# Weights' spectrum from sums and differences of lag pairs, plain fp32 products, and a new stage order in an autocorrelation kernel

## The chip, the cores and the metric

The kernel runs on one core of a Trainium2 chip. The metric is the device time of one execution in microseconds (us), lower is better. Engines: PE is TensorE (PEld its weight loads), DVE VectorE, ACT ScalarE, POOL GpSimd, and SP the engine whose queue issues all DMA transfers here.

## The reference

x and ctx are 16 sequences of 128 positions by 1024 channels, fp32.

```python
x = x + autocorrelation(layernorm(x), ctx, ctx)
x = x + ffn(layernorm(x), A, B, Wr, br)

# autocorrelation, for each channel of q, k, v over the 128 positions
corr = ifft(fft(q) * conj(fft(k))).real
w, idx = top_k(corr, 9);  w = softmax(w)
out[pos] = sum_i w[i] * v[min(idx[i] + pos, 127)]

# ffn: 8 experts of rank 16
scores = 8 * softmax(x @ Wr.T + br)
out = 2 * sum_h scores[h] * (x @ A[h].T) @ B[h].T
```

## The kernel before, in words

The 16 x 1024 channels are cut into 32 groups of 512 (`GW`), so a sequence is two groups. The Fourier transforms are products with constant matrices, which the program gets as one input and keeps in SBUF. A group passes through a hand-written pipeline of slots: in slot s each engine works on the groups s+1 to s-7 at once, in an order that is written out per engine in one loop over `SLOTS` (-2 to 38). Semaphores tie the engines together; an engine executes its own list strictly in order.

A group n goes this way. One slot ahead of its own, PE multiplies the context by two matrices (`context`, real part UR and imaginary part UI, one after the other through the one bank pU), ACT copies each out, and SP sends copies of UR and UI to KQ by DMA. ACT normalises x (`normalised`). In slot n PE forms the spectrum of q in pQ (`spectrum`), DVE multiplies it with KQ (`with_K`, tile P), POOL adds and subtracts the halves (QKR, QKI), and PE transforms back (`correlation`, bank pC). In slot n+1 DVE searches the nine largest lags (`max`, `match_replace`), ACT takes exponentials, and DVE writes the softmax weights W on all 128 lags, zero elsewhere. In slot n+2 PE transposes W (`transposed_W`), ACT copies the result out (WT), PE forms its spectrum (`spectrum_of_W`, banks pWr and pWi), DVE multiplies it with UR and UI (`product`, tile PW), and POOL adds and subtracts (`both`, tile RI). In slot n+3 PE transforms back into pO (`inverse`), DVE adds x (tile x2), and PE transposes that (`transposed_x`). Then come the FFN's first product (`low`), its softmax, a transpose of z, the second product (`ffn_half`), and the store. The last three sequences (`DIRECT`) end on DVE, the others on ACT and POOL.

Three kinds of products (`context`, `spectrum_of_W`, `ffn_half`) go through `split_product`: each operand is cut into a high part in the reduced type fp32r and a low rest, and three fp32r products are summed. The high part is an ACT cast (Chi, WThi, zThi), the rest a subtraction on POOL or DVE (Clo, WTlo, zTlo). The other products are plain fp32, which the trace shows as two records each. `correlation` uses 64 rows of the array per product, alternately the lower and the upper half. At the start, the weights A, Wr and B are transposed on PE (`weights_A`, `weights_B`), and the mean is taken out of A.

## Time and profile before

| | us |
|---|---|
| median of 3 runs | 395.78 (395.09 to 398.0) |
| the profiled execution | 398.14 |
| its span, first to last instruction | 396.3 |
| busy in the span: PE, DVE, POOL, ACT | 342.7, 314.1, 275.6, 253.3 |

The mean granted TensorE clock over the span is 0.953 of full speed. Matmuls are pipelined, so the time that one costs is read from start to start, not from the busy time of one. The idle time of an engine is given with what released it.

### The profile page before, as it was taken

What the parts mean: (1) busy time and instruction counts of PE and PEld (TensorE: products, weight loads), DVE (VectorE), ACT (ScalarE), POOL (GpSimd) and SP (SyncE); (2) the same over time, 40 slices, a digit from 0 to 9 for tenths busy, and PEclk for the clock granted to TensorE, in tenths of its full rate; (3) what the DMA queues carried; (4) which work ended last, traced back from release to release, by engine and by line L of the source; (5) the groups of instructions that cost most, each with busy time, mean ns of one, the idle gap of its engine ahead of it and who ended that gap; (6) DMA issues with size and microseconds to landing.
All of it is one profiled execution on the core that took longest, in us unless ns stands there. A gap on an engine that the chain in (4) does not pass through costs nothing.

```text
span 396.3 us, 6968 instructions
## 1 busy us (share of the span) xinstructions
PE 342.7 (86%) x1948; PEld 223.6 (56%) x1948; DVE 314.1 (79%) x1211; ACT 253.3 (64%) x594; POOL 275.6 (70%) x338
## 2 busy tenths in 40 slices
PE   3728668889999999999999999999999999997764
PEld 1416445546576666666666666565756666665442
DVE  1023787798989989899999999989899998999543
ACT  3244665766776768687777767777767676554420
POOL 1213286767888788888888888888887888767430
PEclk9557699999999999999999999999999999999996
DMA  6463242233335353534334242435353313130202
GB/s 228 101 204 93 63 125 53 66 86 93 93 89 141 94 147 94 146 95 127 115 80 153 59 139 84 137 86 146 91 142 90 94 42 94 42 93 1 81 26 106
DMA packets 23557, 40.00 MB, mean 101 GB/s; under 512 B 3128, under 2 KB 16440, under 8 KB 23520
## 3 DMA queue, kind: packets, MB, share of 16 engines
q1 hardware_dynamic: 23520, 39.57, 35.0%
q8 instruction: 16, 0.26, 0.3%
q14 instruction: 21, 0.17, 0.1%
HBM read 18.58 MB, written 8.39 MB: 68 GB/s over the span
## 4 chain that ended last, share of the span: by engine, by line
PE 40%; ACT 18%; DVE 17%; POOL 11%; issue 8%; DMA 4%; SPq 1%; DVEq 0%; POOLq 0%
PE pO L330 7%; PE pL L368 6%; PE pC L310 5%; POOL WTlo L604 5%; PE pQ L298 4%; DMA CTX<-in_ctx 4%; DVE W L769 4%; DVE PW L675 4%; ACT squares L466 3%; DVE P L682 3%; PE pU L178 3%; ACT UR L528 3%; POOL RI L589 3%; ACT ffn L549 2%; PE pU L180 2%
## 5 line engine op out<-in xcount | busy, mean ns | idle before, releaser
L589 POOL TENSOR_TENSOR RI<-PW 128x512 f32<-128x512 f32 x64 | 81.0, 1276 | 35.2 <-DVE PW L675 35.2
L330 PE MATMUL pO<-RI,M_sb 128*128 128x512 f32 x128 | 64.8, 608 | 5.0 <-POOL RI L589 2.3
L604 POOL TENSOR_TENSOR WTlo<-WT,WThi 128x512 fp32r<-128x512 f32 x32 | 40.8, 1275 | 28.0 <-ACT WT L505 28.0
L617 POOL TENSOR_TENSOR Clo<-CTX,Chi 128x512 fp32r<-128x512 f32 x32 | 41.3, 1289 | 21.9 <-ACT Chi L482 21.9
L178 PE MATMUL pU<-Chi,Mhi 128*128 128x512 f32 x64 | 30.1, 470 | 23.3 <-ACT UR L528 21.4
L682 DVE TENSOR_TENSOR P<-pQ,KQ 128x512 f32<-128x512 f32 x64 | 43.1, 681 | 2.4 <-DMA KQ<-UI 2.2
L769 DVE SCALAR_TENSOR_TENSOR W<-left,pC 128x256 f32<-128x256 f32 x64 | 26.8, 421 | 17.7 <-ACT pC L537 17.4
L368 PE MATMUL pL<-ABT,xT 128*128 128x136 f32 x256 | 36.6, 286 | 1.3 <-ACT xT L532 1.3
L310 PE MATMUL pC<-M_sb,QKR 64*128 64x128 f32 x256 | 29.9, 305 | 8.4 <-DVE W L769 8.4
L537 ACT ACTIVATE pC<-pC,shift 128x128 f32<-128x128 f32 x128 | 36.2, 360 | 0.0
L298 PE MATMUL pQ<-q,M_sb 128*64 128x256 f32 x256 | 35.9, 402 | 0.0
L368 PEld LDWEIGHTS pL<-ABT,xT 128*128 128x128 f32 x256 | 32.9, 189 | 5.0 <-ACT xT L532 1.8
L330 PEld LDWEIGHTS pO<-RI,M_sb 128*128 128x128 f32 x128 | 20.3, 189 | 26.9 <-POOL RI L589 22.3
L709 DVE MATCH_REPLACE8 left<-top,pC 128x128 f32<-128x128 f32 x128 | 34.5, 280 | 0.0
L721 DVE MATCH_REPLACE8 left<-top,left 128x128 f32<-128x128 f32 x128 | 33.9, 276 | 0.0
L572 POOL TENSOR_TENSOR X<-ffn,x 128x512 f32<-128x512 f32 x26 | 33.6, 1291 | 0.0
L310 PEld LDWEIGHTS pC<-M_sb,QKR 64*128 64x128 f32 x256 | 21.4, 195 | 21.1 <-POOL QKI L637 17.1
L178 PEld LDWEIGHTS pU<-Chi,Mhi 128*128 128x128 f32 x64 | 12.4, 193 | 35.6 <-ACT UR L528 30.0
L298 PEld LDWEIGHTS pQ<-q,M_sb 128*64 128x64 f32 x256 | 16.0, 140 | 27.5 <-issue 23.1
L637 POOL TENSOR_TENSOR QKR<-P 128x256 f32<-128x256 f32 x32 | 23.6, 737 | 10.1 <-DVE P L682 10.1
L698 DVE MAX8 top<-pC 128x8 f32<-128x128 f32 x128 | 28.4, 284 | 2.6 <-PE pC L310 2.3
L482 ACT CAST Chi<-CTX 128x512 fp32r<-128x512 f32 x32 | 20.4, 637 | 15.6 <-DMA CTX<-in_ctx 15.6
(119 smaller groups left out, 897.8 us busy)
## 6 DMA issues: line engine op xcount, KB each, us to landing
X<-in_x SPq DMA_DIRECT2D x16, 512.0 KB, 4.3
KQ<-UI SPq DMA_DIRECT2D x64, 128.0 KB, 2.4
CTX<-in_ctx SPq DMA_DIRECT2D x15, 512.0 KB, 3.6
out<-X SPq DMA_DIRECT2D x13, 512.0 KB, 5.0
KQ<-UR SPq DMA_DIRECT2D x64, 64.0 KB, 2.0
out<-X SPq DMA_DIRECT2D x6, 256.0 KB, 2.0
M_sb<-in_mats SPq DMA_DIRECT2D x2, 320.0 KB, 4.9
CTX<-in_ctx SPq DMA_DIRECT2D x2, 256.0 KB, 5.9
```

What stands on the lines that cost most here:

```text
L178: nc.tensor.matmul(bank, lh, rh, start=True, stop=False)
L298: last = mm(pQ[64 * h:64 * h + 64, halves[p]], M["FQ"][:, 64 * p:64 * p + 64], q[s % 2][:, halves[h]], start=True, stop=True)
L310: last = mm(corr[2 * h + t], QK[p][rows, tiles[t]], M[k][rows, :], start=(p == 0), stop=(p == 1))
L330: last = mm(pO[:, :], M[k], RI[p][:, :], start=(p == 0), stop=(p == 1))
L368: last = mm(pLow, xT[h % 2][:, tiles[t]], ABT[:, chunk, :], start=(chunk == 0), stop=(chunk == DC - 1))
L537: last = act.activation(corr[k], corr[k], ACT.Exp, bias=shift[c % 2][:, k:k + 1])
L589: pool.tensor_tensor(RI[p][:, :], PW[:, 2 * p, :], PW[:, 2 * p + 1, :], (ALU.add, ALU.subtract)[p]).then_inc(g_RI, 1)
L604: pool.tensor_tensor(lo[:, :], WT[:, :], hi[:, :].bitcast(FP32), ALU.subtract).then_inc(g_WTlo, 1)
L617: pool.tensor_tensor(lo[:, :], CTX[m // 2 % 2][:, cols[m % 2]], hi[:, :].bitcast(FP32), ALU.subtract).then_inc(c_Clo, 1)
L682: dve.tensor_tensor(P[:, 2 * p:2 * p + 2, :], pQ[:, :].rearrange("p (a c) -> p a c", a=2), KQ[s % 2][:, 1 - p:3 - p, :], ALU.mult).then_in ...
L709: dve.match_replace(left1[:, t, :], top8[:, t, :], corr[t], NEG).then_inc(v_left1, 1)
L769: dve.scalar_tensor_tensor(W[c % 2][:, 2 * b:2 * b + 2, :], left2[:, 2 * b:2 * b + 2, :], NEG, pC[b][:, 0:2, :], ALU.is_equal, ALU.mult).t ...
```

## The change

The lags in CR and CI are reordered so that lag n and lag 127-n stand 64 columns apart in W. POOL forms their sums and differences (SA) from one W buffer, and these are transposed instead of W: the sums land on rows 0 to 63, the differences on rows 64 to 127. The real part of the weights' spectrum is then one product over the first 64 rows, the imaginary part one over the last 64. To make that so, all transforms count positions from the middle of the sequence. All split products become plain fp32 products; the casts and subtractions for them are gone. DVE makes two products of 1024 columns instead of four of 512 (pWr and pWi stand side by side, as do UR and UI) and one W instead of two. Context has three buffers instead of two. The mean and variance of the first two sequences are taken on DVE (`moments`) instead of ACT. The orders on PE, ACT, POOL and DVE are new, the weights' preparation is spread over slots 1 to 4, and the first loads have another order. On POOL the subtractions Clo and WTlo leave, and QK moves ahead of nm2 and `rstd`. On DVE `with_K(1)` now comes before `with_K(0)`, and x2 after both; the direct ends of the last three sequences move up to behind dtop.

```diff
-SETS = ["UR", "UI", "WR", "WI", "FQ", "DR", "DI", "CR", "CI", "I"]
-SPLIT = SETS[:4]
+SETS = ["UR", "UI", "FQ", "CR", "CI", "SA", "DR", "DI", "I"]
+FIRST = 3
...
+    SA = np.concatenate([WR[:, 0:64].T, WI[:, 0:64].T])
+    lags = np.concatenate([n[:64], n[:63:-1]])
+    turn = np.outer(np.arange(1, 64), lags) * (2 * np.pi / L)
+    CR = np.concatenate([((-1.0) ** lags)[None], 2 * np.cos(turn)] * 2) / L
+    CI = np.concatenate([zero, 2 * np.sin(turn)] * 2) / L
...
+        U = [sb(f"U{i}", [128, 2, GW]) for i in range(RING)]
+        UR, UI = ([u[:, p, :] for u in U] for p in range(2))
...
-        W = [sb(f"W{i}", [128, NT, L]) for i in range(2)]
+        W = sb("W", [128, NT, L])
+        SA = [sb(f"SA{i}", [128, NT, L]) for i in range(2)]
...
+        pW = ps("pW", [128, 2, GW])
+        pWr, pWi = (pW[:, p, :] for p in range(2))
...
-            SW = (len(SPLIT) + 1) * L
+            SW = FIRST * L
+            sp.dma_start(CTX[0][:, cols[0]], ctx[0][:, cols[0]]).then_inc(d_first, 16)
+            sp.dma_start(M_sb[:, 0:SW], mats[:, 0:SW]).then_inc(d_mat, 16)
             sp.dma_start(X[:, 0:D], x[0]).then_inc(d_x[0], 16)
-            sp.dma_start(M_sb[:, 0:SW], mats[:, 0:SW]).then_inc(d_mat, 16)
-            sp.dma_start(CTX[0][:, cols[0]], ctx[0][:, cols[0]]).then_inc(d_first, 16)
+            sp.dma_start(CTX[0][:, cols[1]], ctx[0][:, cols[1]]).then_inc(d_ctx[0], 16)
             sp.dma_start(M_sb[:, SW:], mats[:, SW:]).then_inc(d_mat2, 16)
-            sp.dma_start(CTX[0][:, cols[1]], ctx[0][:, cols[1]]).then_inc(d_ctx[0], 16)
-            sp.dma_start(A_sb, A.rearrange("h r d -> (h r) d")).then_inc(d_AW, 16)
-            sp.dma_start(W_sb, Wr).then_inc(d_AW, 16)
 
             def less_urgent():
 
+                sp.dma_start(CTX[1][:, :], ctx[1]).then_inc(d_ctx[1], 16)
                 sp.dma_start(X[:, D:2 * D], x[1]).then_inc(d_x[1], 16)
+                sp.dma_start(A_sb, A.rearrange("h r d -> (h r) d")).then_inc(d_AW, 16)
+                sp.dma_start(W_sb, Wr).then_inc(d_AW, 16)
                 sp.dma_start(br_sb[:, :], br.partition_broadcast(128)).then_inc(d_B, 16)
-                sp.dma_start(B_sb.rearrange("p h c r -> p h (c r)"),
-                             B.rearrange("h (p c) r -> p h (c r)", p=128)).then_inc(d_B, 16)
-                sp.dma_start(CTX[1][:, :], ctx[1]).then_inc(d_ctx[1], 16)
...
-                    if n == 0:
-                        less_urgent()
...
                 if s == -1:
-                    sp.wait_ge(d_x[0], 16)
+                    less_urgent()
+                if s == 0:
+                    sp.dma_start(CTX[2][:, :], ctx[2]).then_inc(d_ctx[2], 16)
                     sp.dma_start(X[:, 2 * D:3 * D], x[2]).then_inc(d_x[0], 16)
+                if s == 1:
+                    sp.dma_start(B_sb[:, :, :, :].rearrange("p h c r -> p h (c r)"),
+                                 B.rearrange("h (p c) r -> p h (c r)", p=128)).then_inc(d_B, 16)
+                j = (s + 5) // 2
+                if s % 2 == 1 and s > 0 and j < NSEQ:
+
+                    wait(sp, t_UI, 2 * (j - CTXS) + 2)
+                    sp.dma_start(CTX[j % CTXS][:, :], ctx[j]).then_inc(d_ctx[j % CTXS], 16)
...
-                    mm(pWi[:, :], X[:, 0:128], X[:, 0:GW], start=True, stop=True)
+                    mm(pWi[:, :], CTX[0][:, 0:128], CTX[0][:, cols[0]], start=True, stop=True)
...
-                wait(pe, v_W, 2 * (g + 1))
+                wait(pe, g_SA, 2 * (g + 1))
                 wait(pe, a_UI, min(g + 3, NG))
                 for t in range(NT):
-                    last = nc.tensor.transpose(pU[:, tiles[t]], W[g % 2][:, t, :], M["I"])
+                    last = nc.tensor.transpose(pU[:, tiles[t]], SA[g % 2][:, t, :], M["I"])
...
+                if h == 0:
+                    pe.wait_ge(v_ABT, 1)
                 wait(pe, a_XT, h)
-                f = h - 4
+                if h == 2:
+                    pe.wait_ge(a_setup, DC // 2 + 2)
+                f = h - 3
...
-                w_halves = [m[:, :] for m in WThl]
-                wait(pe, g_WTlo, g + 1)
-                wait(pe, v_PW, 4 * g)
+                wait(pe, a_WT, g + 1)
+                wait(pe, v_PW[0], g)
+                wait(pe, v_PW[1], g)
                 if g == 0:
-                    pe.wait_ge(a_setup, DC // 2 + 2)
-                split_product(pWr[:, :], MS["WR"], w_halves).then_inc(t_Wr, 1)
-                split_product(pWi[:, :], MS["WI"], w_halves).then_inc(t_Wi, 1)
+                    pe.wait_ge(a_setup, DC // 2)
+                mm(pWr[:, :], M["SA"][0:64, :], WT[0:64, :], start=True, stop=True).then_inc(t_Wr, 1)
+                mm(pWi[:, :], M["SA"][64:128, :], WT[64:128, :], start=True, stop=True).then_inc(t_Wi, 1)
...
-                split_product(pU[:, :], MS[k], [m[:, :] for m in Chl[n % 2]]).then_inc(done, 1)
+                mm(pU[:, :], M[k], CTX[n // 2 % CTXS][:, cols[n % 2]], start=True, stop=True).then_inc(done, 1)
...
-                wait(pe, v_zTlo, f // 2 + 1)
-                wait(pe, a_XT, min(f + 4, NG))
-                if not there(f + 3):
+                wait(pe, a_zT, f // 2 + 1)
+                wait(pe, a_XT, min(f + 3, NG))
+                if not there(f + 2):
                     wait(pe, v_out, f - 2 * BY_POOL)
-                split_product(pO[:, :], [m[:, :] for m in zThl], [m[:, cols[f % 2]] for m in BThl]).then_inc(t_F, 1)
-
-            pe.wait_ge(d_x[0], 16)
+                mm(pO[:, :], zT[:, :], BT[:, cols[f % 2]], start=True, stop=True).then_inc(t_F, 1)
...
+            pe.wait_ge(d_first, 16)
             busy(WARM_UP)
-            pe.wait_ge(v_M, 1)
+            pe.wait_ge(d_mat, 16)
             for s in SLOTS:
-                n, g, h, y, f = s + 1, s - 2, s - 3, s - 5, s - 6
-                if s == 0:
-                    weights_A()
-                if s == 1:
-                    weights_B()
-                if y % 2 == 1 and there(y):
-                    transposed_z(y)
+                n, g, h, l, e, f = s + 1, s - 2, s - 3, s - 4, s - 4, s - 6
+                if s == 4:
+                    pe.wait_ge(v_ABT, 1)
+                if there(l):
+                    low(l)
+                if there(f):
+                    ffn_half(f)
+                if there(s):
+                    spectrum(s)
                 if there(g):
                     transposed_W(g)
                 if there(h):
                     inverse(h)
-                if there(s):
-                    spectrum(s)
-                if there(g):
-                    spectrum_of_W(g)
                 if there(n):
 
-                    wait(pe, c_Clo, n + 1)
+                    if n == 0:
+                        pe.wait_ge(d_first, 16)
+                    else:
+                        wait(pe, d_ctx[n // 2 % CTXS], 16 * (n // 2 // CTXS + 1))
                     wait(pe, a_UI, n)
                     wait(pe, a_WT, g + 1)
                     context(n, "UR", t_UR)
+                if there(g):
+                    spectrum_of_W(g)
                 if there(h):
                     transposed_x(h)
                 if there(n):
 
                     wait(pe, a_UR, n + 1)
                     context(n, "UI", t_UI)
-                if s == 3:
-                    pe.wait_ge(v_ABT, 1)
-                if h % 2 == 1 and there(h):
-                    low(h)
-                if s == 6:
-                    pe.wait_ge(g_BTlo, 2)
-                if there(f):
-                    ffn_half(f)
                 if there(s):
                     correlation(s)
-                if h % 2 == 0 and there(h):
-                    low(h)
+                if s == 1:
+                    weights_A()
+                if s == 2:
+                    mean_of_A()
+                if s == 4:
+                    weights_B(0)
+                    weights_B(1)
+                if e % 2 == 1 and there(e):
+                    transposed_z(e)
...
+                    act.copy(zT[:, :], pZ).then_inc(a_zT, 1)
+                if s == 2:
+                    weights_A()
                 if there(f) and f // 2 < BY_POOL:
 
                     wait(act, g_out, f - 1)
...
                     act.activation(ffn[:, cols[f % 2]], pO[:, :], ACT.Copy, scale=rs2l[f // 2 % 2][:, :]).then_inc(a_F, 1)
-                if there(s + 3):
-                    high(s + 3)
+                if there(g):
+
+                    wait(act, t_WT, g + 1)
+                    act.copy(WT[:, :], pU[:, :]).then_inc(a_WT, 1)
+                if there(c):
+
...
+                if there(c):
+
+                    wait(act, v_shift, c + 1)
+                    for k in range(NT):
+                        last = act.activation(corr[k], corr[k], ACT.Exp, bias=shift[c % 2][:, k:k + 1])
+                    last.then_inc(a_E, 1)
+                if there(n):
+
+                    wait(act, t_UR, n + 1)
+                    act.copy(UR[n % RING], pU[:, :]).then_inc(a_UR, 1)
+                if s % 2 == 0 and s > 0 and there(s + 2):
+                    deviation(s // 2 + 1)
+                if s % 2 == 1 and there(s + 3) and s > 0:
+                    mean(s // 2 + 2)
+                if there(h):
+
+                    wait(act, t_XT, h + 1)
+                    act.copy(xT[h % 2][:, :], pO[:, :]).then_inc(a_XT, 1)
+                if there(n):
+
+                    wait(act, t_UI, n + 1)
+                    act.copy(UI[n % RING], pU[:, :]).then_inc(a_UI, 1)
+                if there(n):
+                    normalised(n)
+                if s == 4:
+                    weights_B(0)
+                    weights_B(1)
...
+                if there(c):
+
+                    for p, op in enumerate((ALU.add, ALU.subtract)):
+                        wait(pool, v_W, c + 1)
+                        wait(pool, t_WT, c - 1)
+                        pool.tensor_tensor(SA[c % 2][:, :, 64 * p:64 * p + 64], W[:, :, 0:64], W[:, :, 64:128],
+                                           op).then_inc(g_SA, 1)
...
+            def moments(j):
+
+                dve.wait_ge(d_x[j], 16)
+                wait(dve, v_moments, j)
+                for p in range(2):
+                    dve.bn_stats(x_parts[:, p, :], X[:, columns(2 * j + p)]).then_inc(v_parts, 1)
+                dve.wait_ge(v_parts, 2 * (j + 1))
+                dve.bn_aggr(x_moments[j][:, :], x_parts[:, :, :]).then_inc(v_moments, 1)
...
-            def product(p, k, g):
+            def product(p, g):
 
                 r = g % RING
-                wait(dve, (t_Wr, t_Wi)[k], g + 1)
-                if p == 0 and k == 0:
+                wait(dve, t_Wr, g + 1)
+                wait(dve, t_Wi, g + 1)
+                if p == 0:
                     wait(dve, d_last[r], 16 * (g // RING + 1))
-                dve.tensor_tensor(PW[:, 2 * p + k, :], (pWr, pWi)[k][:, :], (UR, UI)[p ^ k][r][:, :], ALU.mult).then_inc(v_PW, 1)
+                if g == 0:
+                    dve.wait_ge(t_setup, DC // 2)
+                if p == 0:
+                    dve.tensor_tensor(PW[:, 0:2, :], pW[:, :, :], U[r][:, :, :], ALU.mult).then_inc(v_PW[p], 1)
+                else:
+                    dve.tensor_tensor(PW[:, 2:4, :], pW[:, :, :], U[r][:, ::-1, :], ALU.mult).then_inc(v_PW[p], 1)
...
+                if s in (-1, 0):
+                    moments(s + 1)
+                if s == 3:
+                    centre()
+                    weights()
...
+                if there(s):
+                    with_K(1, s)
...
+                if there(s):
+                    with_K(0, s)
...
+                if there(c):
+
+                    wait(dve, v_left2, NT * (c + 1))
+                    wait(dve, g_SA, 2 * c)
+                    wait(dve, a_E, c + 1)
+                    dve.scalar_tensor_tensor(W[:, :, :].rearrange("p (b t) l -> p b t l", b=2),
+                                             left2[:, :, :].rearrange("p (b t) l -> p b t l", b=2), NEG,
+                                             pC01[:, :, 0:2, :], ALU.is_equal, ALU.mult).then_inc(v_W, 1)
                 if there(g):
-                    product(0, 0, g)
...
+                    product(0, g)
                 if there(g):
-                    product(0, 1, g)
-                    product(1, 0, g)
-                    product(1, 1, g)
...
+                    product(1, g)
```

## Rows read from the trace of the kernel before

**Rows 1.** Busy time by stage, two stretches at the start and one in the middle.

```profile
0.00:10.00 10.00, 3.97 (x6) 1.66 (x7) 1.20 (x3) 3.94 (x5) 1.70 (x7) 1.00 0.69 226
10.00:20.00 10.00, 7.49 (x25) 4.27 (x25) 0.00 (x0) 2.63 (x6) 2.25 (x4) 0.53 0.42 107
...
171.00:192.00 21.00, 20.02 (x121) 13.30 (x120) 19.14 (x76) 15.60 (x39) 17.50 (x22) 1.00 0.41 114
```

**Rows 2.** Timeline of PE over a pair of slots (start, us, instruction, idle before).

```profile
192.94 0.49 PE L310 MATMUL pC<-M_sb,QKR 64*128 64x128 f32 x4 [0.41 <-DVE W L769]
...
194.03 1.19 PE L368 MATMUL pL<-ABT,xT 128*128 128x136 f32 x8
...
195.61 1.88 PE L330 MATMUL pO<-RI,M_sb 128*128 128x512 f32 x4
197.42 1.08 PE L298 MATMUL pQ<-q,M_sb 128*64 128x256 f32 x8
198.44 0.50 PE L178 MATMUL pWr<-WThi,Mhi 128*128 128x512 f32 x1
...
199.94 0.39 PE L178 MATMUL pU<-Chi,Mhi 128*128 128x512 f32 x1
...
200.62 0.60 PE L352 MATMUL pO<-M_sb,x 128*128 128x128 f32 x4
201.46 0.50 PE L178 MATMUL pU<-Chi,Mhi 128*128 128x512 f32 x1 [0.24 <-ACT UR L528]
...
202.26 1.09 PE L368 MATMUL pL<-ABT,xT 128*128 128x136 f32 x8
203.10 0.48 PE L178 MATMUL pO<-BThi,zThi 128*128 128x512 f32 x1
...
203.98 0.49 PE L310 MATMUL pC<-M_sb,QKR 64*128 64x128 f32 x4
...
205.56 2.19 PE L330 MATMUL pO<-RI,M_sb 128*128 128x512 f32 x4
207.68 1.08 PE L298 MATMUL pQ<-q,M_sb 128*64 128x256 f32 x8
...
213.91 0.38 PE L310 MATMUL pC<-M_sb,QKR 64*128 64x128 f32 x2 [0.40 <-DVE W L769]
```

**Rows 3.** Timeline of PE, the correlation of slot 5.

```profile
87.85 0.49 PE L310 MATMUL pC<-M_sb,QKR 64*128 64x128 f32 x4 [1.09 <-DVE W L769]
```

**Rows 4.** Chain of waits in the same pair (start, us, what).

```profile
204.82 0.51 ACT Chi L482
...
206.47 0.48 ACT WThi L504
...
207.51 1.27 POOL WTlo L604
...
212.93 0.85 DVE W L769 x2
```

**Rows 5.** The correlation's line, all its instructions with first and last start.

```profile
L310 PE MATMUL pC<-M_sb,QKR x256: 272/272/579, 32.4 to 360.9; 64*128 64x128 f32 x128
```

**Rows 6.** Groups of instructions by line and shape, whole span.

```profile
L637 POOL TENSOR_TENSOR QKR<-P 128x256 f32<-128x256 f32 x32 | 23.6, 737 | 10.1 <-DVE P L682 10.1
...
L675 DVE TENSOR_TENSOR PW<-pWr,UR 128x512 f32<-128x512 f32 x32 | 21.6, 676 | 0.0
...
L702 DVE TENSOR_TENSOR zTlo<-pQ,zThi 128x128 fp32r<-128x128 f32 x16 | 4.7, 291 | 4.7 <-ACT zThi L500 4.7
```

**Rows 7.** Start of the span, timeline.

```profile
4.15 3.45 PE L289 MATMUL pWi<-X 128*128 128x512 f32 x4 [4.15 <-DMA X<-in_x]
...
26.64 1.29 DVE L682 TENSOR_TENSOR P<-pQ,KQ 128x512 f32<-128x512 f32 x2 [2.17 <-DMA KQ<-UI]
```

**Rows 8.** Start of the span, chain of waits.

```profile
15.73 9.73 DMA CTX<-in_ctx
```

**Rows 9.** Transposes of A, group by line.

```profile
L266 PE MATMUL pL<-M_sb,PW 128*128 128x128 f32 x2 | 0.9, 444 | 0.0
```

More of the change, by code:

```diff
@@ L145, in build @@
         d_x = [sem(f"d_x{i}") for i in range(2)]
-        d_ctx = [sem(f"d_ctx{i}") for i in range(2)]
+        d_ctx = [sem(f"d_ctx{i}") for i in range(CTXS)]
         d_k = [sem(f"d_k{i}") for i in range(RING)]
@@ L456, in deviation @@
             def deviation(j):
-                wait(act, a_mean1, j + 1)
+                wait(act, a_mean1, j - 1)
                 wait(act, g_ve1, j)
@@ L524, in _ @@
                                    accum_out=lsum[:, :]).then_inc(a_le, 1)
-                if there(n):
-                    wait(act, t_UR, n + 1)
-                    act.copy(UR[n % RING][:, :], pU[:, :]).then_inc(a_UR, 1)
-                if there(h):
-                    wait(act, t_XT, h + 1)
-                    act.copy(xT[h % 2][:, :], pO[:, :]).then_inc(a_XT, 1)
                 if there(c):
@@ L631, in _ @@
                                        ALU.add, ALU.mult).then_inc(g_nm2, 1)
-                if there(s):
-                    for p, op in enumerate((ALU.add, ALU.subtract)):
-                        wait(pool, v_P, 2 * s + p + 1)
-                        wait(pool, t_C, s)
-                        pool.tensor_tensor(QK[p][:, :], P[:, 2 * p, :], P[:, 2 * p + 1, :], op).then_inc(g_QK, 1)
+                if s == -2:
+                    rstd(0)
+                if s % 2 == 0 and there(s) and there(s + 2):
+                    rstd(s // 2 + 1)
                 if there(g):
@@ L718, in _ @@
                                       ALU.add).then_inc(v_dtop, 1)
+                if there(f) and f // 2 >= BY_POOL:
+                    wait(dve, t_F, f + 1)
+                    wait(dve, g_rs2l, f // 2 + 1)
+                    dve.scalar_tensor_tensor(X[:, columns(f)], pO[:, :], rs2l[f // 2 % 2][:, :],
+                                             x2[f // 2 % 3][:, cols[f % 2]], ALU.mult, ALU.add).then_inc(v_out, 1)
+                if s in (-1, 0):
[3 more added lines that the diff above has]
+                    weights()
                 if there(c):
+                    wait(dve, v_nine, c + 1)
                     for t in range(NT):
```

254 lines of the change are left out of this document (79 added, 175 removed).

## The prediction

> **What bounds the kernel now.** I read the busy time by stage first. In a stretch of 21 us in the middle (columns after the stretch: busy time and count for PE, PEld, DVE, ACT and POOL, granted clock, DMA share, GB/s) PE is busy 20.02 us, DVE 19.14, ACT 15.60 and POOL 17.50, at a granted clock of 1.00 [rows 1]. Two engines are nearly full. PE's timeline then shows what a pair of slots costs: the correlations of slots 15 and 17 start at 192.94 and 213.91, so 20.97 us [rows 2]; from slot 5 (87.85) to slot 15 five pairs go at 21.0 each [rows 2, 3], and on to the last correlation (360.9) at about the same [rows 5]. Inside the pair PE stands still for 0.24 us before the second context product (the reader is to see the same gap once in each slot), for 0.40 before the correlation, and the second inverse takes 2.12 us where the first took 1.81 [rows 2]. That is 1.19 us; PE's own work is thus about 19.8 of 20.97.
>
> The chain of waits says why PE cannot close these gaps. It leaves PE after the second context product, goes through ACT's queue (the cast Chi at 204.82, the cast WThi at 206.47), through POOL's subtraction WTlo, through DVE until W at 212.93, and comes back to PE at 213.91 [rows 2, 4]. The pair's 21 us are the length of this ring, half on PE and half off it. Outside the steady part there are two ends: everything up to the correlation of slot 5 at 87.85 [rows 3], eight slots of which the first ones have little to do, and 35.4 us from the last correlation to the end of the span at 396.3 [rows 5].
>
> **Part by part, steady slots.** (1) The three-product splits go. Off PE, each slot loses two ACT casts (0.51 and 0.48 on the chain), and two POOL subtractions of 128x512, WTlo with 1.27 and Clo of the same shape [rows 4]; the pair loses DVE's zTlo. The chain itself loses 0.51 + 0.48 + 1.27 = 2.26 us, so the ring would be 18.7 us. That is below PE's own work, so PE's work is late next.
>
> (2) PE's work rises. A plain product of 512 columns is half an inverse, 1.81 / 2 = 0.9 us [rows 2]; I take 0.88, since that includes the start of a group. Split, the first context product takes 0.68, the second 0.80, an FFN half 0.88 with what follows it [rows 2]; I take 0.75 for the mean FFN half. Three such groups per slot go from 2.23 to 2.64, so +0.41.
>
> (3) The weights' spectrum takes 1.50 us as two splits (198.44 to 199.94) [rows 2] and becomes two plain products of 64 rows each. No row shows two such products of 512 columns; the nearest is the correlation, sixteen half-products of 128 columns on alternating row halves in 1.09 us (192.94 to 194.03), where sixteen quarters of the inverse's 0.45 would be 1.81 [rows 2]. So halves overlap, to 0.60. With all of that overlap the new pair takes 1.72 x 0.60 = 1.03, with none 1.81. Only the second pass of the first product and the first pass of the second stand side by side here, as there is no third: three passes of 0.43 give 1.29. With the restart I take 1.4, so -0.1. Per pair of slots PE goes from 19.8 to 19.8 + 2 x (0.41 - 0.1) = 20.4; part of the 0.1 restarts between kinds of product goes with the split, so I take 20.2 (bounds 19.5 and 21.3).
>
> The Trainium skill speaks against this part: TensorEngine Tiling, section Key Properties, says that changing the tiling mode drains the engine, and the new spectrum stands as a 64-row step between full-size ones, so two more changes in each slot. At 0.1 us for each, an estimate from the 0.88 of the FFN half ahead of the correlation against 0.80 of the context product, that would be 0.4 us a pair and 5 us in all, which lies within the range. The same page, section Theoretical Speedup, gives up to 2x for 64 rows, which would make the spectrum 0.9 us and belongs to the third rival below; the correlation's row shows 1.7x for eight products in a row, not for two.
>
> (4) DVE: the two W, 0.85 together [rows 4], become one of 512 columns, between 0.68 (a product of that width) and 0.85; the four products of 676 ns [rows 6] become two of 1024 columns, between 1.2 and 1.35 each. With zTlo's 0.29 [rows 6] away, a pair falls from 19.14 to about 18.4. That costs the end nothing: DVE has 1.8 us of cover below PE's 20.2. The products now wait for both halves of the spectrum; behind that wait stands only the next slot's search, which needs the correlation that PE issues later anyway. If the cover is gone, each late us is a late us of the next search.
>
> (5) POOL: two sums SA of 128x256 are added, at 0.74 each as QK of that shape [rows 6], twice that if the strided halves cost; with the subtractions away POOL falls from 17.5 to about 15.4 a pair (18.3 at worst), so it hides. SA stands between W and the transposes of the next slot, which start some 2 us after it by my placing.
>
> (6) Stage order. Placing one slot from the end of a correlation: low and the FFN half to 2.0, spectrum to 3.0, transposes 3.45, inverse 5.2, first context 6.1, weights' spectrum 7.5, x transposes 8.0, second context 8.9, correlation 10.1. Off PE: the FFN copy out of pO (ACT) is done at 2.75 and the inverse needs it at 3.45; the copy of UR now stands behind the four exponentials, done at 7.0 and needed at 8.0; W is done at 7.6 and needed at 8.9. Each wait has 0.7 us or more of cover (PE's steps by [rows 2], ACT's and DVE's by their kind in [rows 4, 6], 0.5 us for a copy of 512 columns). SP's context load now waits for the second context product of a group two slots back, and nothing urgent is queued behind it for long; KQ's copies of UI are issued at about 9.6 and needed at 14.5. I keep 0.1 us of waits: **a pair of 20.3, so -0.7**, and the thirteen pairs from slot 5 to the last make 13 x 0.7 = -9.1.
>
> **The head.** Today PE's two warm-up products start at 4.15 and take 3.45 us [rows 7]; the chain later waits for a context load from 15.73 for 9.73 us [rows 8], and the first product P on DVE starts at 26.64, released by a KQ transfer issued after such loads [rows 7]; the first correlation starts at 32.4 [rows 5]. After: the first context half is first in the queue and is half of the bytes that release PE now (3 to 4 us); warm-up 3.45; context, copy, context, copy 0.9 to 1.7, 0.6, 0.9 to 1.7, 0.6 (the granted clock between 10 and 20 us is 0.53, the lower level [rows 1]): 11 us. KQ's copies go ahead of the big loads. The next context and x[1] follow, 1 MB at today's 226 GB/s of the first 10 us [rows 1]: about 18 us. DVE's statistics of x[1] stand ahead of P: no row shows them, two passes over 512 columns are 1.4 (one pass 0.68 [rows 6]), at most twice that. P twice, two sums of 0.74, first correlation at 22.4: -10.
>
> From there to slot 5 I count as long as now (55.5 us). The subtractions leave these slots too, but the transposes of A, hidden now in an idle stretch, come onto PE's path behind the second correlation: eight of 0.44 at the lower clock [rows 9] and eight narrow ones, 2 to 5 us. ACT's four copies of them stand ahead of the exponential of slot 2 (up to 2 us); B's two rounds through one bank, transposes, a copy (0.5 to 1.2 us) and the way back, hold slot 4 for some 3 us. So the correlation of slot 5 comes 10 us earlier; bounds 5 and 14.
>
> **The tail.** One WTlo, WThi and zTlo (1.27 + 0.48 + 0.29) leave the last groups' path and the FFN halves lose a product each; plain products cost 0.1 to 0.3 more, at the lower clock. -2.5, bounds 0 and -5.
>
> **Sum.** The profiled execution took 398.14 us, span 396.3. -10 - 9.1 - 2.5 = -21.6: 376.5. The median of the runs, 395.78, is 0.994 of the profiled time: **374**. The bounds of the three terms together (+5, +8, +2.5 and -4, -10, -2.5) are not all reached at once; I take 368 to 381 for this case.
>
> **Rivals.** First, the waits stay: PE's 1.19 us are handshakes with ACT and DVE, not the long ring, and the new order has as many; PE's extra 0.4 comes on top. For it: the 0.24 before the second context is a plain round trip through the UR copy. Against: the new order puts 1.9 us of other products into that gap. Pair 21.0 to 21.4, time 381 to 390.
> Second, slower: the row halves do not overlap and drain at each end, 1.9 us for the spectrum, on top of waits that stay: 2 x (0.41 + 0.4) = +1.6 a pair, 22.6, so 13 x 1.6 - 12.5 = +8: 404. It decides from +0.96 a pair (12.5 / 13). Against it stands the correlation's overlap.
> Third, better: the halves overlap fully and nothing waits, 19.5 a pair with the head at its good end: 358 to 366.
>
> **How the numbers follow.** Forecast 0.55, waits stay 0.22, slower 0.06, better 0.17. About 1% is what a measurement of this kernel can tell from no change; of the waits-stay case a fifth lies within 1%, and some of a weaker head: faster 0.87, same 0.07, slower 0.06. The range 361 to 389 leaves out the slower case and the far ends of the other two.
>
> **What would show it.** In the profile after, a pair of slots of 20.3 with PE's gaps nearly gone; the spectrum of W about 1.4 from its first start to the next step's; W and the products at 0.7 and 1.2; the first correlation near 22 and that of slot 5 near 78. Wrong would be: PE gaps over 0.5 us a pair with ACT or POOL as releaser, a spectrum near 1.9, or the DMA of KQ still releasing P in the first slots.

## The result, and the profile after

The kernel after takes 369.12 us (median of 4 runs, 367.21 to 371.02) against 395.43 (4 runs, 395.01 to 398.0): a ratio of 0.933 with an interval of 0.927 to 0.939. The profiled run took 367.21 us with a span of 365.4. The forecast was 374, range 361 to 389, mostly faster: right in sign and within the range, 5 us too slow. The profiled run is the fastest of its four; their times rise as their mean granted clock falls (367.21 us at 0.971, 371.02 at 0.957).

The first part of the profile's page of the kernel after (busy time, share of the span, instructions):

```profile
PE 333.6 (91%) x1788; PEld 174.8 (48%) x1788; DVE 307.3 (84%) x1103; ACT 219.4 (60%) x521; POOL 235.7 (64%) x336
```

Busy time in one pair of slots of the kernel after, by engine as in [rows 1]:

```profile
183.74:203.32 19.58, 19.58 (x111) 10.30 (x109) 18.65 (x69) 13.87 (x34) 15.16 (x22) 1.00 0.45 122
```

PE is busy for all 19.58 us, where before its marked idle times and the late second half of an inverse come to about 1.2 of 21 [rows 2] (by starts it was more, see the part on why the prediction was right). DVE has 18.65 and so 0.93 us of cover. PE's timeline over one slot, which answers to [rows 2]:

```profile
184.15 0.49 PE L316 MATMUL pC<-M_sb,QKR 64*128 64x128 f32 x4
...
185.24 1.19 PE L379 MATMUL pL<-ABT,xT 128*128 128x136 f32 x8
186.27 1.02 PE L390 MATMUL pO<-BT,zT 128*128 128x512 f32 x2
187.22 1.08 PE L304 MATMUL pQ<-q,M_sb 128*64 128x256 f32 x8
188.24 0.66 PE L325 MATMUL pU<-M_sb,SA 128*128 128x128 f32 x4
188.73 1.88 PE L340 MATMUL pO<-RI,M_sb 128*128 128x512 f32 x4
190.45 1.02 PE L355 MATMUL pU<-CTX,M_sb 128*128 128x512 f32 x2
191.40 0.69 PE L350 MATMUL pW<-WT,M_sb 64*128 64x512 f32 x1
191.41 0.69 PE L351 MATMUL pW<-WT,M_sb 64*128 64x512 f32 x1
191.94 0.59 PE L350 MATMUL pW<-WT,M_sb 64*128 64x512 f32 x1
191.94 0.59 PE L351 MATMUL pW<-WT,M_sb 64*128 64x512 f32 x1
192.46 0.66 PE L362 MATMUL pO<-M_sb,x 128*128 128x128 f32 x4
192.95 1.02 PE L355 MATMUL pU<-CTX,M_sb 128*128 128x512 f32 x2
193.91 0.49 PE L316 MATMUL pC<-M_sb,QKR 64*128 64x128 f32 x4
```

No line of the slot carries an idle time. Costs are read from the differences between starts, since the ends of matmuls are modelled and overlap. The weights' spectrum shows four records: the first passes of both products start at 191.40 and 191.41, the second passes both at 191.94, and the next step at 192.46. The two stand fully side by side and take 1.06 us.

Where the 30.9 us of span went (start of the correlation of slot 5, of the last slot, end): before 87.85, 360.23, 396.3; after 76.41, 329.90, 365.4. The head gives 11.4, thirteen pairs give 272.4 - 253.5 = 18.9 (20.95 to 19.50 each), the tail 0.6. By the medians the gain is smaller, 26.3 us, as the traced run of before took 398.14 us and that of after is its fastest. For the runs below a pair is always the mean of the twelve from slot 6 to slot 30, which leaves the ends out: 21.01 before, 19.58 after.

### The profile page after: what moved, and what is told of

It is laid out like the page before. It is cut to its first block, busy times and chain, and to the rows that moved or that the text cites. A ratio compares the mean times of both kernels' runs of the same rounds, so it can differ in the third digit from the quotient of the medians.

```text
span 365.4 us, 6587 instructions
## 1 busy us (share of the span) xinstructions
PE 333.6 (91%) x1788; PEld 174.8 (48%) x1788; DVE 307.3 (84%) x1103; ACT 219.4 (60%) x521; POOL 235.7 (64%) x336
## 3 DMA queue, kind: packets, MB, share of 16 engines
q1 hardware_dynamic: 23520, 39.50, 37.4%
## 4 chain that ended last, share of the span: by engine, by line
POOL 45%; issue 28%; PE 16%; DVE 5%; ACT 3%; DMA 2%; SPq 1%; POOLq 0%; DVEq 0%; ACTq 0%
POOL RI L575 17%; POOL X L554 8%; POOL SA L602 6%; POOL QKI L596 5%; PE pO L340 3%; POOL rs L588 2%; PE pC L316 2%; PE pU L355 2%; POOL rs L568 2%; PE pO L390 2%; PE pL L379 2%; DMA X<-in_x 1%; PE pW L350 1%; PE pW L294 1%; POOL nm L609 1%
## 5 line engine op out<-in xcount | busy, mean ns | idle before, releaser
L355 PE MATMUL pU<-CTX,M_sb 128*128 128x512 f32 x128 | 67.3, 608 | 5.3 <-ACT U L524 4.5
L340 PE MATMUL pO<-RI,M_sb 128*128 128x512 f32 x128 | 60.5, 595 | 4.5 <-issue 2.7
L602 POOL TENSOR_TENSOR SA<-W 128x256 f32<-128x256 f32 x64 | 45.4, 730 | 5.2 <-DVE W L745 4.5
L656 DVE TENSOR_TENSOR PW<-pW,U 128x1024 f32<-128x1024 f32 x32 | 39.1, 1223 | 1.9 <-PE pW L350 0.2
L501 ACT COPY WT<-pU 128x512 f32<-128x512 f32 x32 | 18.8, 586 | 33.6 <-PE pU L325 33.6
L658 DVE TENSOR_TENSOR PW<-pW,U 128x1024 f32<-128x1024 f32 x32 | 38.8, 1214 | 0.0
L351 PE MATMUL pW<-WT,M_sb 64*128 64x512 f32 x64 | 35.9, 641 | 0.0
L350 PE MATMUL pW<-WT,M_sb 64*128 64x512 f32 x64 | 35.9, 641 | 0.0
L497 ACT ACTIVATE ffn<-pO,rs2l 128x512 f32<-128x512 f32 x26 | 17.9, 687 | 28.7 <-PE pO L390 20.4
L316 PEld LDWEIGHTS pC<-M_sb,QKR 64*128 64x128 f32 x256 | 20.4, 194 | 30.3 <-issue 18.9
L390 PE MATMUL pO<-BT,zT 128*128 128x512 f32 x64 | 32.9, 595 | 1.3 <-DVE X L691 0.9
```

Of the source, the lines that this page charges most:

```text
L316: last = mm(corr[2 * h + t], QK[p][rows, tiles[t]], M[k][rows, :], start=(p == 0), stop=(p == 1))
L340: last = mm(pO[:, :], M[k], RI[p][:, :], start=(p == 0), stop=(p == 1))
L350: mm(pWr[:, :], M["SA"][0:64, :], WT[0:64, :], start=True, stop=True).then_inc(t_Wr, 1)
L355: mm(pU[:, :], M[k], CTX[n // 2 % CTXS][:, cols[n % 2]], start=True, stop=True).then_inc(done, 1)
L390: mm(pO[:, :], zT[:, :], BT[:, cols[f % 2]], start=True, stop=True).then_inc(t_F, 1)
L602: pool.tensor_tensor(SA[c % 2][:, :, 64 * p:64 * p + 64], W[:, :, 0:64], W[:, :, 64:128], op).then_inc(g_SA, 1)
```

## Experiments on the steady slots

The question: what sets 19.58, and what made it so? Theory 1 says TensorE's own work; the rivals say DVE, which is nearly full, or a ring of waits.

**halves_apart.** The two products of the weights' spectrum are kept from running side by side, nothing else.

```
 mm(pWr, M["SA"][0:64, :], WT[0:64, :])
+transposed_x(h)
 mm(pWi, M["SA"][64:128, :], WT[64:128, :])
-transposed_x(h)
```

> Only the place of one product changes: the transpose of the result goes between the two 64-row products of the weights' spectrum, so that they can't run side by side. In the kernel after they take 1.06 us together; one alone has two passes of 0.53. Theory 1 (side by side is what they gain, and TensorE's own work sets the period): 1.81 in place of 1.06, +0.75 a slot, 30 slots, +22 us, about 391. Theory 2 (DVE at 19.07 of 20 us or the waits set the period and TensorE has slack): under +5 us, 369 to 374. Theory 3 (the drain on going between tile shapes is what the pair pays, and side by side is not needed): no change or faster.

410.31 us, ratio 1.031 (1.028 to 1.035): about 40 us slower than after, nearly twice what theory 1 had. PE is still busy in all of 20 us, a pair takes 22.07. Of 44 us more of span 31 lie in the thirteen pairs, 7 in the head and 6 in the tail. The timeline of PE in that run:

```profile
200.09 1.02 PE L358 MATMUL pU<-CTX,M_sb 128*128 128x512 f32 x2
201.04 1.12 PE L350 MATMUL pW<-WT,M_sb 64*128 64x512 f32 x2
202.10 0.66 PE L365 MATMUL pO<-M_sb,x 128*128 128x128 f32 x4
202.68 1.12 PE L354 MATMUL pW<-WT,M_sb 64*128 64x512 f32 x2
203.73 1.12 PE L358 MATMUL pU<-CTX,M_sb 128*128 128x512 f32 x2
204.79 0.49 PE L316 MATMUL pC<-M_sb,QKR 64*128 64x128 f32 x4
```

One 64-row product alone takes 1.06 and 1.05 us to the next start, as much as both together in the kernel after; the x transposes take 0.58 in place of 0.49 and the second context product 1.06 in place of 0.96. So theory 1 holds on what bounds: PE's list is 1.24 us a slot dearer, and that is what the pair grew by. I read the surplus over 0.75 as the price of two more changes between 64-row and 128-row steps; no run makes such a change and nothing else.

**full_spectrum.** Lag pairs undone: natural lag order, no sums on POOL, two buffers for W again, two products over 128 rows.

```
-mm(pWr, M["SA"][0:64, :], WT[0:64, :]);  mm(pWi, M["SA"][64:128, :], WT[64:128, :])
+mm(pWr, M["WR"], WT);                    mm(pWi, M["WI"], WT)
-transpose(pU, SA[g % 2]);  SA sums on POOL
+transpose(pU, W[g % 2])
```

> Sums and differences of lag pairs taken out again: natural lag order, POOL makes none, the weights themselves are transposed, and their spectrum is two plain products over 128 rows with whole matrices. Theory 1 (TensorE's work sets the period): two plain products of 0.88 to 0.95 in place of 1.06, +0.7 to +0.85 a slot, +21 to +26 us, 390 to 395, so that nearly the whole gain of the change over 395 hangs on the lag pairs. Theory 2 (the gain comes from the split operands' casts and subtractions leaving the ring): under +6 us, as POOL's two additions of 0.73 leave the ring as well.

385.79 us, ratio 0.970 (0.966 to 0.973), a pair of 20.60 with PE busy throughout. Its PE timeline:

```profile
188.94 1.02 PE L353 MATMUL pU<-CTX,M_sb 128*128 128x512 f32 x2
189.80 1.02 PE L348 MATMUL pW<-WT,M_sb 128*128 128x512 f32 x2
190.66 1.02 PE L349 MATMUL pW<-WT,M_sb 128*128 128x512 f32 x2
191.52 0.60 PE L360 MATMUL pO<-M_sb,x 128*128 128x128 f32 x4
191.95 1.02 PE L353 MATMUL pU<-CTX,M_sb 128*128 128x512 f32 x2
```

Two whole products take 1.72 us, 0.66 more than the pair. But the context product ahead of them now takes 0.86 in place of 0.95, and the x transposes 0.43 in place of 0.49, as no shape changes there: 0.66 - 0.09 - 0.06 = 0.51 a slot, and the pair's difference is 1.02. Theory 1 in kind, below its size; the lag pairs are worth some 15 us in the new order.

**narrow_products.** DVE's two products of 1024 columns become four of 512 again.

> Only DVE's products with the context's spectrum are narrow again: four of 128x512 (0.68 us each in the kernel before) in place of two of 128x1024 (1.22), +0.28 a slot, DVE 19.07 to about 19.6 us in a pair of 19.50. Theory 1 (TensorE sets the period and DVE has 0.4 us of slack a pair): +0 to +3 us. Theory 2 (DVE is as much the bound as TensorE, since the chain from correlation to weights runs through it): +0.3 to +0.56 a pair, +5 to +9 us, about 376.

368.95 us, ratio 0.928 (0.925 to 0.930): no change, and the pair is 19.58 to the hundredth. One pair of that run:

```profile
186.06:205.64 19.58, 19.58 (x111) 10.30 (x110) 18.87 (x74) 13.88 (x33) 15.15 (x22) 1.00 0.43 122
```

DVE's work grows by 0.22 us only (the four overlap at their ends: 2.48 us where the two take 2.35), and its cover takes that. Theory 1 holds; the wider products bring nothing yet.

**split_context**, then **subtraction_earlier.** The context products go back to split operands, first with POOL's subtraction behind the sums SA, then ahead of QK.

```
-mm(pU, M[k], CTX[...])
+split_product(pU, MS[k], Chl[n % 2])     # from group 8 on
+act.copy(Chi, CTX)                       # end of ACT's slot
+pool: Clo = CTX - Chi                    # behind SA / ahead of QK
```

> From group 8 on the two context products go back to split operands (three products of the short form; 0.68 and 0.80 us in the kernel before against 0.95 here), with the cast on ScalarE and the subtraction on GpSimd, which have 6 and 5 us of 20 free. TensorE 0.2 to 0.28 less for each, 0.8 to 1.1 us a pair. Theory 1 (TensorE's work alone sets the period): 19.5 to 18.6 a pair, 12 pairs, -10 us, about 359. Theory 2 (DVE, 19.07 us of work a pair, is right behind): -0.2 to -0.4 a pair, -3 to -5 us. Theory 3 (the split's ring returns: the context's copies come late because GpSimd's subtraction stands behind the sums of the weights): slower, +5 us or more.

411.08 us, ratio 1.033 (1.031 to 1.036), a pair of 22.77 with PE busy for only 17.3 of 20 us: theory 3 by its number, though what comes late is not the context's copies. POOL's and PE's timelines of it:

```profile
180.32 1.26 POOL L636 TENSOR_TENSOR Clo<-CTX,Chi 128x512 fp32r<-128x512 f32 x1 [2.00 <-ACT Chi L500]
...
183.07 2.49 POOL L603 TENSOR_TENSOR RI<-PW 128x512 f32<-128x512 f32 x2
...
184.48 2.26 PE L355 MATMUL pO<-RI,M_sb 128*128 128x512 f32 x4 [1.40 <-POOL RI L603]
```

POOL stands 2.00 us for the cast, its sums RI come late, and the inverse waits.

> The kernel of the run split_context (411) with the subtraction of the context's low part moved on GpSimd from behind the sums of the weights to ahead of the products with the keys, where GpSimd stands idle up to 3 us a slot. Theory 1 (the place of the subtraction made the ring: the sums for the inverse, 1.27 us each, came late behind it): back to a pair of 19.0 to 19.6 in place of 22.77, 362 to 369. Theory 2 (the split products themselves are slower among plain ones, as the first of three took 0.63 us against 0.33 for the later ones): no gaps on TensorE, but 20 to 21 a pair, 372 to 388. Theory 3 (the cast at the end of ScalarE's slot makes the ring): above 400.

383.6 us, ratio 0.966 (0.962 to 0.970), a pair of 20.65. By the number that is theory 2, but its sign, no gaps, is missing. The place was worth 2.1 us a pair, so theory 1 has the cause of most of the loss, but not its end: in every second slot the context product waits 1.47 us, since the subtraction now stands behind the FFN's sum (the profile names no releaser there, but Clo ends at 199.72).

```profile
197.23 1.27 POOL L582 TENSOR_TENSOR X<-ffn,x 128x512 f32<-128x512 f32 x1
198.45 1.27 POOL L623 TENSOR_TENSOR Clo<-CTX,Chi 128x512 fp32r<-128x512 f32 x1
...
199.82 0.47 PE L193 MATMUL pU<-Chi,Mhi 128*128 128x512 f32 x1 [1.47 <-issue]
```

The other slot, without a wait, shows what the split itself is worth: 203.02 to 212.58 is 9.56 us, where the same slot after takes 9.83 (193.91 to 203.74). Plain context products thus cost TensorE 0.27 us a slot, and what they buy is POOL's and ACT's time.

## Experiments on the old stage order

**plain_in_before.** The kernel before with plain products alone.

> The kernel before with one part of the change alone: context, weights' spectrum and FFN as plain fp32 products over 128 rows (casts, subtractions and the split of the matrices gone, three buffers for the context), in the old stage order, with the old loads, narrow products, no lag pairs. By the runs so far a plain product takes 0.86 to 0.95 us where the split ones took 0.68 to 0.80, so TensorE's work grows by about 1.4 us a pair, 19.8 to 21.2. Theory 1 (TensorE's work sets the period once the splits are gone): a pair of 21.2 to 21.5 against 20.95, +4 to +8 us, less up to 4 us at the start where the split of the matrices goes: 393 to 403. Theory 2 (the ring through the casts and subtractions was what the kernel before paid, and losing 2.26 us of it is the gain): 370 to 385.

399.61 us, ratio 1.007 (1.005 to 1.010), a pair of 21.83: theory 1 by the time, with a pair longer than its 21.2 to 21.5. Not all waits went with the ring. PE in that run:

```profile
209.19 0.60 PE L348 MATMUL pO<-M_sb,x 128*128 128x128 f32 x4
210.02 1.12 PE L341 MATMUL pU<-CTX,M_sb 128*128 128x512 f32 x2 [0.24 <-ACT UR L510]
```

From the x transposes to the second context product it is 0.83 us, where the transposes alone take 0.43 (full_spectrum), so PE stands 0.40 for the copy of UR; with 0.41 in the other slot and 0.13 ahead of a correlation that is 0.94 a pair. The steady slots lose 0.8 a pair against before, while the head and the tail gain: the correlation of slot 5 is at 81.08 (87.85 before) and 34.0 us follow the last one (36.1). Leaving the ring is thus worth nothing in all, as TensorE has more to do.

**plain_and_pairs.** The lag pairs on top of it, order and loads still old.

> The kernel of the run plain_in_before with the lag pairs added: sums and differences on GpSimd, weights' spectrum from two 64-row products side by side (1.06 us in place of 1.72); stage order, loads and narrow products as before. Theory 1 (TensorE's work is all that counts, the order nothing): about 20.1 a pair, 380 to 386. Theory 2 (the new stage order is needed: in the old one the transpose of the weights stands first in the slot, right behind the correlation, and would wait for the two additions of 0.73 us that the new order hides behind the low-rank products, the FFN and the spectrum): +1 to +1.5 us a slot on top of 20.1, 22 to 23 a pair, 410 to 428, slower than before.

400.08 us, ratio 1.009 (1.006 to 1.012), a pair of 21.83 again. TensorE's spectrum has become 1.06 us and nothing is gained; both theories miss the number. POOL's and PE's timelines:

```profile
211.63 1.42 POOL L607 TENSOR_TENSOR SA<-W 128x256 f32<-128x256 f32 x2 [1.63 <-DVE W L724]
213.00 1.28 POOL L569 TENSOR_TENSOR RI<-PW 128x512 f32<-128x512 f32 x1
...
214.39 1.27 POOL L569 TENSOR_TENSOR RI<-PW 128x512 f32<-128x512 f32 x1
...
214.43 1.10 PE L333 MATMUL pO<-RI,M_sb 128*128 128x512 f32 x2
215.71 1.12 PE L333 MATMUL pO<-RI,M_sb 128*128 128x512 f32 x2 [0.19 <-POOL RI L569]
216.77 1.08 PE L301 MATMUL pQ<-q,M_sb 128*64 128x256 f32 x8
```

The inverse takes 2.34 us from start to start where it takes 1.72 after: its second half waits for RI, which stands behind SA on POOL. It is not the transpose that waits for SA, as theory 2 had it, but the step behind it.

**exponentials_earlier.** One step of the new order added: on ACT the four exponentials ahead of the copies of UR and x.

> The kernel of the run plain_and_pairs (400, a pair of 21.83) with one step of the new order: ScalarE takes the four exponentials ahead of the copies of the real context spectrum and of x, as the kernel after does. In plain_and_pairs DVE waited 0.69 and 1.74 us a pair for them ahead of the weights, and the sums and the inverse came behind that. Theory 1 (this ring, TensorE's context product, its copy, the exponentials, the weights, their sums, the inverse, set 21.83): 20.0 to 20.8 a pair, 372 to 385. Theory 2 (the old place of the transpose, first in the slot behind the correlation, is what holds it): 21.4 to 21.9 a pair, 394 to 401.

399.41 us, ratio 1.005 (1.003 to 1.008), a pair of 21.84, the number of theory 2, but its mechanism is not in the trace: the transposes follow the correlation without a wait. Theory 1 falls by the number, though its wait is gone: DVE no longer waits for the exponentials, and the inverse is back at 1.82. What took its place (ACT, PE, DVE):

```profile
207.49 1.12 ACT L517 ACTIVATE pC<-pC,shift 128x128 f32<-128x128 f32 x4 [0.18 <-DVE shift L704]
208.51 0.62 ACT L523 COPY UR<-pU 128x512 f32<-128x512 f32 x1
...
209.17 1.12 PE L347 MATMUL pU<-CTX,M_sb 128*128 128x512 f32 x2 [1.61 <-ACT UR L523]
...
211.09 0.49 PE L313 MATMUL pC<-M_sb,QKR 64*128 64x128 f32 x4
...
212.30 0.89 DVE L658 MAX8 top<-pC 128x8 f32<-128x128 f32 x4 [0.94 <-PE pC L313]
```

The copy of UR now stands behind the exponentials, the second context product waits 1.61 us for it, FFN and correlation stand behind that on PE, and DVE's search waits for the correlation (0.94 here, 2.12 in the other slot). The new order puts FFN and low behind the correlation, which takes them out of this ring; that this step does it is argued, as no run moves it alone. The pairs of slots side by side: old order 21.83 without and 21.83 with lag pairs; new order 20.60 without and 19.58 with. That the new order's wider products are in the second line too changes nothing (narrow_products). Order and pairs need each other. Which steps of the new order are needed was not taken apart. That the three kernels in the old order agree to 0.01 us though their waits differ is not explained by these runs.

## Experiments on the head

**old_loads.** The kernel after with the first transfers in the old order.

> The kernel after with the first loads in the old order (x ahead of the matrices and the first half context; the router's and the second sequence's loads between the two pairs of transfers of the first keys). Theory 1 (the order of loads carries much of the 11.4 us that the first correlation came earlier): the first correlation at 25 to 28 in place of 21.0, +4 to +7 us, 373 to 376. Theory 2 (the 11.4 us come from the split of the matrices on DVE, 4.15 us, from the moments on DVE in place of ScalarE and from the weights moved behind the first correlation; the loads are hidden): under +1.5 us.

374.74 us, ratio 0.945 (0.940 to 0.949), some 5 us slower. The correlation of slot 5 moves from 76.41 to 82.02, so the loads carry about 5.6 of the head's 11.4 us (narrow_products, with the first slots of the kernel after, has this correlation at 78.31, so one trace is good to some 2 us). DVE's first products P in that run:

```profile
23.90 1.29 DVE L664 TENSOR_TENSOR P<-pQ,KQ 128x512 f32<-128x512 f32 x2 [4.93 <-DMA KQ<-U]
```

P waits for the keys' transfer again, as in [rows 7], and the first correlation starts at 26.73. For the other 5.8 us plain_in_before is the nearest run: with the old loads, order and statistics, but no operand split, its first correlation is at 25.97 and that of slot 5 at 81.08, 6.4 and 6.8 earlier than before. So leaving the splits can account for all of that part; the statistics on DVE and the later transposes of A were not tried by themselves.

**statistics_later.** DVE's statistics of the second sequence go behind the first two products P.

> The kernel after with one step moved: the second sequence's statistics on DVE stand behind the first group's products with the keys, not ahead of them. In the kernel after DVE waits for x of the second sequence until 16.77, so those products start at 18.22, while the keys were asked for by 11.7 us (landing took 2 to 4.5 us). Theory 1 (that wait is on the path to the first correlation, and what is won there stays won): products at 13.5 to 14.5, first correlation at 16.5 to 17.5 in place of 21.0, -3.5 to -4.5 us, 364 to 366. Theory 2 (it is given back in the next two slots, where q of the second sequence or the loads come last): under -1 us.

364.71 us, ratio 0.917 (0.911 to 0.922). In the kernel after, then in this run:

```profile
16.77 1.29 DVE L629 BATCH_NORM_STATS2 x_parts<-X 128x6 f32<-128x512 f32 x2 [8.05 <-DMA X<-in_x]
...
18.22 1.24 DVE L665 TENSOR_TENSOR P<-pQ,KQ 128x512 f32<-128x512 f32 x2
...
21.00 0.80 PE L316 MATMUL pC<-M_sb,QKR 64*128 64x128 f32 x4 [5.94 <-POOL QKI L596]
```

```profile
14.69 1.29 DVE L665 TENSOR_TENSOR P<-pQ,KQ 128x512 f32<-128x512 f32 x2 [6.12 <-DMA KQ<-U]
...
17.53 0.49 PE L316 MATMUL pC<-M_sb,QKR 64*128 64x128 f32 x4 [1.35 <-POOL QKI L596]
...
26.10 2.08 PE L355 MATMUL pU<-CTX,M_sb 128*128 128x512 f32 x2 [5.35 <-ACT U L524]
```

3.5 us at the first correlation have become 4.5 at slot 5 (71.91): theory 1. The correlation itself got shorter (0.49 against 0.80 for its first four), as PE had stood still for 1.35 us before it and not for 5.94, and the granted clock was still 1.00.

**head_filled.** PE's 5.35 us of idle time in that run are used: UR copied ahead of the exponentials in slot 1, and the transposes of A put before the second correlation.

```
 if s == 1: weights_A()          # PE: moved from behind correlation(s)
 if there(s): correlation(s)
 if s == 1: context_copy(n)      # ACT: ahead of the exponentials
```

> The kernel of the run statistics_later (364.7) with two more steps moved in the slot of the first weights: ScalarE copies the real context spectrum ahead of the exponentials in that one slot, and TensorE transposes the router's and the low-rank weights just ahead of the second correlation, in the 5.35 us in which it stood idle there, in place of behind it. Theory 1 (what is saved at the start stays saved): the second correlation 1.5 us earlier (26.5 in place of 28.1), 3.3 us of transposes off the path behind it, the exponentials of the top values no longer behind their copies: -4 to -6 us, 359 to 361. Theory 2 (the path is DVE's and the loads' there): 0 to -2 us.

359.2 us, ratio 0.906 (0.901 to 0.910): theory 1, and faster than both kernels. The second correlation starts at 25.79, slot 5 at 66.75. Busy time and granted clock of one stretch, first after, then here (the last three columns are clock, DMA share, GB/s):

```profile
20.00:25.00 5.00, 4.00 (x25) 2.64 (x25) 1.84 (x13) 0.00 (x0) 1.95 (x5) 0.50 0.74 277
```

```profile
20.00:25.00 5.00, 4.30 (x18) 2.49 (x18) 4.27 (x22) 2.22 (x8) 0.85 (x2) 1.00 0.88 314
```

## Why the prediction was right, and where it was off

**What bounds, and what comes next: right, but not by step (1) alone.** Step (1) said that the ring falls below PE's own work and PE is late next. In the kernel after PE has no gap left, and of the runs in the new order that leave PE's queue full, each moved by what its PE work changed. But plain_in_before, without the ring, kept 0.94 us of waits a pair, most of them the round trip through the copy of UR that the first rival named. They went only with the new order; in the kernel after, the waits that the first two rivals kept did not come. With plain products and the old order the kernel is 0.7% slower.

**PE's own work before: read too high, 19.8 for about 19.3.** The working added up the marked idle times, and a mark counts from the modelled end of the product before it. By starts, more is waiting. PE in the kernel before, from the spectrum of q at 207.68 to the correlation at 213.91 [rows 2]:

```profile
208.83 0.50 PE L178 MATMUL pWr<-WThi,Mhi 128*128 128x512 f32 x1
...
211.03 0.60 PE L352 MATMUL pO<-M_sb,x 128*128 128x128 f32 x4
211.86 0.50 PE L178 MATMUL pU<-Chi,Mhi 128*128 128x512 f32 x1 [0.24 <-ACT UR L528]
...
212.67 0.39 PE L178 MATMUL pO<-BThi,zThi 128*128 128x512 f32 x1
```

The x transposes and the wait take 0.83 and 0.84 [rows 2] where the transposes alone take 0.43; the spectrum of q takes 1.15 in place of 1.02; the FFN half ahead of the second correlation takes 1.24 in place of 0.8 to 0.9. With the inverse's 0.31 that is 1.6 to 1.7 us a pair and not 1.19. So PE's own work rose by about 0.3 a pair, to 19.58 (0.4 was forecast), and what the change gained in the steady slots are those waits.

**Step (2), plain products, +0.41 a slot: a little low.** A plain product takes 0.86 to 0.96 us. The three groups take 2.86 a slot, where their split forms took some 2.32, so +0.54; about 0.27 of it is shown for the two context products by the slot of subtraction_earlier that has no wait.

**Step (3), the weights' spectrum, mis-sized: 1.4 foretold, 1.06 measured.** It was argued that only the second pass of the first product and the first of the second stand side by side. The rows show both first passes starting together and both second passes together. That is 0.34 a slot, 0.68 a pair, 8.8 of the 9.8 us between -9.1 and -18.9. That 20.3 less 0.68 is nearly the measured 19.58 is in part luck: the level was another 0.5 a pair too high and the 0.1 of waits is gone, while the plain products cost 0.26 more and the 0.2 that was taken off for restarts did not go, as low, the transposes and the inverse together take 0.14 more. The mechanism was that of the third rival. Its 358 to 366 were missed by the head (-11.4 where its good end was -14), the tail (1.9 us, below) and the step from the profiled run to the median: that was 0.994 for the kernel before and is 1.005 for this one.

The rule set against this part held as well: the Trainium skill, TensorEngine Tiling, Key Properties, has the engine drain on a change of tiling mode. The trace agrees with such a price: the same context product takes 0.86 us before another 128-row step, 0.95 before a 64-row one and 1.06 between two 64-row steps. The forecast's 0.1 for a change was about its size, and the change pays for it. Of the up to 2x for 64 rows that the Trainium skill gives on the same page, Theoretical Speedup, the trace shows nearly all between 64-row products, 1.06 side by side against 1.06 and 1.05 apart, where each also pays for its changes of mode; against two whole 128-row products it is 1.6x (1.72).

**Steps (4) and (5): right and without effect.** DVE 18.65 a pair (18.4 foretold), POOL 15.16 (15.4). W took 0.68, a product of 1024 columns 1.22, an SA 0.73.

**Step (6), the order: right in its placing, too modest in its weight.** It was to keep waits at 0.1 a pair; the trace marks none. That the lag pairs are worth nothing without it was not seen.

**The head: -10 foretold, -11.4 measured.** First correlation at 21.0 (22.4 foretold), held by the statistics of x[1] as the working had it. From there to slot 5 it is 55.4 us, as counted (55.5 before), but that was taken over and not worked out: the costs and gains named for it cancelled, and in head_filled the same stretch takes 50.2.

**The tail: -2.5 foretold, -0.6 measured.** The last correlation is followed by 35.5 us now and 36.1 before. PE waits there after each of the last groups' steps (2.24 us before one inverse, 1.93 before a z). The term took the operations removed as if all of them stood on that path. Nor is 0.6 the change's work: in the last 5 us the granted clock was 0.50 before and 0.96 after, and old_loads and statistics_later, with the same tail code as after and 0.50 at their end, take 37.4. With plain products in the old order (plain_in_before, clock 1.00 to the end) the tail takes 34.0. So the products can have given what was foretold and the new order taken it back; one trace each, and which of its steps stand in the way was not tried.

## What to carry to other kernels

A sum of one engine's work is a good forecast only where nothing else waits, and that work has to be read from start to start: marked idle times left out some 0.5 us a pair here. So price an operation change together with the order that gives its results time: here plain products in the old order cost 0.8 us a pair and lag pairs gave nothing back, while in the new order the lag pairs alone were worth 1.0. Two half-height products paid here when they stood on different row halves right behind each other, and cost more than whole ones when a step of another shape came between; keep steps of one shape together. And look at the first slots by themselves: three steps moved there gave another 10 us.

## What the hardware showed that was not expected

Two products of 64 rows by 512 columns on different row halves run pass by pass (record by record in the trace) at the same time, 1.06 us for both; one alone between 128-row steps takes 1.05, more than a 128-row product among its like (0.86). The granted clock at the start fell where PE stood still: in the kernel after it was 0.50, the lower of its two levels, from 17 us, within PE's 5.94 us without work, to 27, and a correlation's first four products took 0.80 us in place of 0.49. With that stretch filled (head_filled) it was 1.00 through to 34. That is not the whole of it, as in narrow_products, with the same first slots as after, it was also 0.50 from 13 to 15 us.
